# First two MLP chunks normalised, and fc1's weights loaded, inside the neighbourhood attention; late row statistics moved into the MLP

**Profiler page.** The page is one execution under the profiler, slowest core; times in us unless marked ns, Lnnn a source line. Parts: engine busy times, 40 slices in busy tenths (PEclk is TensorE's granted clock), DMA queues, the critical chain, the costliest instruction groups (busy, mean ns, idle before and its releaser), DMA issues. The chain is left out here.

```text
span 966.8 us, 13691 instructions; the slowest of 8 cores (961.3 to 966.8 us)
## 1 busy us (share of the span) xinstructions
PE 862.1 (89%) x4862; PEld 591.7 (61%) x4862; DVE 666.5 (69%) x1326; ACT 494.6 (51%) x831; POOL 337.9 (35%) x313
## 2 busy tenths in 40 slices
PE   6879999999999799999877897499799987777997
PEld 3545555555555678888655786399677765552553
DVE  2568989898986865455796775674652466778775
ACT  3468888788884622223253775353132333413775
POOL 0056666666765001100037873040668032100000
PEclk9789999999999999999998999799899999986999
DMA  5000000000000100000255451400000000000000
GB/s 117 1 1 1 1 0 1 1 1 0 1 1 0 31 0 1 1 1 1 44 134 157 145 156 53 123 2 1 1 1 0 1 1 1 0 1 0 12 12 22
DMA packets 39250, 24.80 MB, mean 26 GB/s; under 512 B 2832, under 2 KB 38288, under 8 KB 39184
## 3 DMA queue, kind: packets, MB, share of 16 engines
q1 hardware_dynamic: 38640, 23.68, 9.2%
q10 hardware_dynamic: 544, 0.26, 0.1%
HBM read 18.68 MB, written 8.91 MB: 29 GB/s over the span
## 5 line engine op out<-in xcount | busy, mean ns | idle before, releaser
L394 POOL TENSOR_TENSOR l_exps_low<-l_exps,l_exps_high 128x512 fp32r<-128x512 f32 x128 | 161.2, 1287 | 74.7 <-ACT l_exps_high L343 74.6
L411 DVE TENSOR_SCALAR_CACHE_REDUCE l_exps<-l_score 128x1024 f32<-128x1024 f32 x128 | 151.4, 1219 | 7.1 <-PE l_score L204 7.0
L331 ACT ACTIVATE l_exps<-l_exps,l_neg_max 128x4096 f32<-128x4096 f32 x32 | 119.0, 3718 | 3.0 <-DVE l_neg_max L416 0.3
L343 ACT ACTIVATE l_exps_high<-l_exps 128x512 fp32r<-128x512 f32 x128 | 75.6, 623 | 53.1 <-PE l_work L227 36.2
L227 PE MATMUL l_value<-l_exps,l_h_scaled 128*128 128x512 f32 x150 | 76.5, 591 | 0.0
L436 DVE TENSOR_TENSOR l_x_ch<-l_x_ch,l_value 128x512 f32<-128x512 f32 x70 | 48.0, 686 | 17.0 <-PE l_value L227 15.8
L79 PE MATMUL l_value<-l_exps_high,l_tok_low 128*128 128x512 f32 x128 | 53.8, 421 | 3.7 <-DVE l_exps_low L868 2.6
L727 ACT ACTIVATE l_plain<-l_energy 128x512 f32<-128x512 f32 x40 | 23.9, 599 | 62.1 <-PE l_energy L616 26.5
L2378 ACT ACTIVATE l_exps<-l_score 128x512 f32<-128x512 f32 (+3 forms) x80 | 40.9, 542 | 28.7 <-PE l_score L2229 21.1
L227 PE MATMUL l_work<-l_exps,l_h_scaled 128*128 128x512 f32 x106 | 55.0, 601 | 0.2 <-ACT l_h_scaled L352 0.2
L79 PE MATMUL l_work<-l_ahead_plane_high,l_ahead_w_low 128*128 128x512 f32 (+1 forms) x120 | 51.7, 430 | 3.7 <-ACT l_exps L2310 3.7
(11 more groups left out here) (312 smaller groups left out, 2197.9 us busy)
## 6 DMA issues: line engine op xcount, KB each, us to landing
l2a_v_tile<-l_v_regions SPq DMA_DIRECT2D x32, 196.0 KB
l_v_regions<-l_v SPq DMA_DIRECT2D x16, 168.0 KB
l_y<-whole_tok_b SPq DMA_DIRECT2D x8, 256.0 KB, 3.5
whole_tok_a<-l_y SPq DMA_DIRECT2D x4, 512.0 KB, 6.1
l_v<-l2a_n_tok SPq DMA_DIRECT2D x8, 256.0 KB
l2b_w_stage<-in_l_w SPq DMA_DIRECT2D x1, 1152.0 KB, 9.0
whole_tok_a<-in_x SPq DMA_DIRECT2D x2, 512.0 KB, 8.1
out<-whole_tok_b SPq DMA_DIRECT2D x4, 256.0 KB, 2.3
```

Of the source, the lines that this page charges most:

```text
L331: act.activation(exps[:, slot, :], exps[:, slot, :], ACT.Exp, bias=neg_max[:, slot:slot + 1], accum_out=total[:, slot:slot + 1]).then_inc( ...
L343: act.activation(exps_high[:, i % HALVES, :], exps[:, t % RING, c * CHUNK:(c + 1) * CHUNK], ACT.Copy).then_inc(exps_high_ready, 1)
L394: pool.tensor_tensor(exps_low[:, i % HALVES, :], exps[:, t % RING, c * CHUNK:(c + 1) * CHUNK], exps_high[:, i % HALVES, :].bitcast(F32), A ...
L411: dve.tensor_scalar(exps[:, slot, q * QUARTER:(q + 1) * QUARTER], score_ps[i % 2][:, :], 1.0, None, ALU.mult, ALU.max, accum_out=quarter_m ...
```

**Timings so far.**

| | before |
|---|---|
| time, median of 3 | 970.2 us (968.88 to 972.22) |
| the profiled execution's own time | 968.71 us |
| its span, slowest core (all: 961.3 to 966.8) | 966.8 us |
| TensorE matmuls busy | 862.1 us (89%) |
| VectorE busy | 666.5 us (69%) |
| ScalarE busy | 494.6 us (51%) |
| GpSimd busy | 337.9 us (35%) |
| mean granted TensorE clock, slowest core | 0.951 of full speed |

**Computes.**

```python
def _L2_conv_ref(x, ...):                      # x: (4, 64, 64, 128)
    def _ln(x, g, b):
        m = jnp.mean(x, axis=-1, keepdims=True)
        v = jnp.mean(jnp.square(x - m), axis=-1, keepdims=True)
        return (x - m) * jax.lax.rsqrt(v + EPS) * g + b
...
    h = x + _neighborhood_attention(_ln(x, ln1_g, ln1_b), qkv_w, qkv_b, rpb, proj_w, proj_b)
    y = _ln(h, ln2_g, ln2_b)
    y = jax.nn.gelu(y @ fc1_w + fc1_b, approximate=False) @ fc2_w + fc2_b   # fc1: 128 -> 512, fc2: 512 -> 128
    return h + y
```

**Modification.**

- In the last rounds of the attention ScalarE takes the square root of the variances of tiles 0 to 11 (instead of a warming Sqrt at the end), and VectorE inverts them and normalises tiles 0 to 7 into the array tok_b, ahead of its last four additions.
- SyncE loads fc1's weights at the attention's end into tiles 24 to 27 of tok_b; the MLP loads only fc2's, for which TensorE waits ahead of down(0).
- The statistics of tiles 16 to 31 leave the attention's end. In the MLP VectorE takes them after it has split chunk 0 and normalised tiles 8 to 11; ScalarE takes the square root for tiles 12 to 31 after chunk 0's Gelus and the copies of chunks 1 and 2; inversion and the rest of the normalising follow.
- GpSimd's additions of fc2's bias, which write tok_b, also wait until chunks 0 and 1 are transposed and fc1's weights are split.

```diff
@@ -898,6 +898,10 @@
 SCALE = float(C // HEADS) ** -0.5
+READY_TILES, FIRST_TILES = 12, 8
+FC1_TILES = slice(24, 28)
+
+
 def region_start(block):
     return min(max(block * SIDE - EDGE, 0), HW - REACH)
@@ -928,7 +932,7 @@
     return bass.AP(first.tensor, first.offset, [list(first.ap[0])] + [list(d) for d in dims])
-def neighbourhood_attention(nc, x, x_stored, x_tok, res, res_mean_var, v_dram, v_regions, early, bias, bias_in, dense, dense_cleared, norm):
+def neighbourhood_attention(nc, x, x_stored, x_tok, res, res_mean_var, v_dram, v_regions, early, bias, bias_in, dense, dense_cleared, norm, w_fc1, fc_in):
@@ -1005,6 +1009,7 @@
         pre_uses.append(("keys", 7))
         LATE = [(16, 24), (24, TILES)]
+        LATE_TILES = TILES - LATE[0][0]
         DVE_TILES, ACT_TILES = 2, 2
         def pieces_until(k):
@@ -1074,6 +1079,10 @@
                 load_values(sp, k)
                 for g in SECOND_SPREAD.get(k, ()):
                     spread_values(sp, g, 1)
+
+            sp.dma_start(x_tok[:, FC1_TILES, :].rearrange("p t c -> p (t c)"), w_fc1).then_inc(fc_in, 16)
+
+            sp.wait_ge(fc_in, 16)
         @block.gpsimd
         def _(pool):
@@ -1326,8 +1335,11 @@
                     act.activation(logits[:, s, :, :], logits[:, s, :, :], ACT.Exp).then_inc(exp_ready, 1)
                 if i >= 3:
                     take_out(i - 3)
-
-            act.activation(warm[:, :], eps[:, :], ACT.Sqrt)
+                if i == UNITS:
+
+                    act.wait_ge(stat_ready, LATE_TILES + READY_TILES)
+                    variance = res_mean_var[:, 0:READY_TILES, 1]
+                    act.activation(variance, variance, ACT.Sqrt, bias=eps[:, 0:1]).then_inc(std_ready, 1)
         @block.vector
         def _(dve):
@@ -1468,7 +1480,7 @@
                 dve.wait_ge(res_stat, 4 * b + 4)
                 dve.sem_inc(waited, 1)
                 for m in range(4):
-                    dve.bn_aggr(res_mean_var[:, 4 * b + m, :], stats[:, 4 * b + m, :])
+                    dve.bn_aggr(res_mean_var[:, 4 * b + m, :], stats[:, 4 * b + m, :]).then_inc(stat_ready, 1)
             for i in range(UNITS + 2):
                 if i < UNITS:
@@ -1482,17 +1494,21 @@
                     if 0 <= i - 3 - PROJECT_AT < 4:
                         res_stats(i - 3 - PROJECT_AT)
                         res_aggregate(i - 3 - PROJECT_AT)
+
+            dve.wait_ge(std_ready, len(LATE) + 1)
+            deviation = res_mean_var[:, 0:READY_TILES, 1]
+            dve.reciprocal(deviation, deviation).then_inc(inverse_std, 1)
+
+            dve.wait_ge(inverse_std, 2 * len(LATE) + 1)
+            for t in range(FIRST_TILES):
+                dve.tensor_scalar(x_tok[:, t, :], res[:, t, :], res_mean_var[:, t, 0:1], res_mean_var[:, t, 1:2], ALU.subtract, ALU.mult)
             add_projected(1, range(4))
-            for b in range(4, 8):
-                res_stats(b)
-            for b in range(4, 8):
-                res_aggregate(b)
 HID = 4 * C
-def mlp(nc, h_tok, mean_var, res, w_fc1, w_fc2, early, ahead):
+def mlp(nc, h_tok, mean_var, res, w_fc2, fc_in, early, ahead):
     F = HID // P
     with ExitStack() as ctx:
@@ -1504,21 +1520,20 @@
         w_stage = mem.sb("w_stage", [P, ahead.STAGE])
         point = n_tok[:, 0:ahead.ROW // C, :].rearrange("p t c -> p (t c)")
         hidden = mem.sb("hidden", [P, 2, F, CHUNK])
-        fc1_w = hidden[:, 1, 0, :]
+        fc1_w = res[:, FC1_TILES, :].rearrange("p t c -> p (t c)")
         fc1_high = mem.sb("fc1_high", [P, HID], F32R)
         fc1_low = mem.sb("fc1_low", [P, HID], F32R)
         fc2_w = mem.sb("fc2_w", [P, F, C])
         col, row, ident = (early.tile[n] for n in ("l2b_cols", "l2b_row", "ident"))
-        std = mem.sb("std", [P, TILES])
+        stats = mem.sb("stats", [P, TILES // 2, 6])
         eps = mem.sb("eps", [P, 1])
         turn_ps = [mem.ps(f"turn{i}", [P, CHUNK]) for i in range(2)]
         hid_ps = [mem.ps(f"hid{i}", [P, CHUNK]) for i in range(3)]
         out_ps = [mem.ps(f"out{i}", [P, CHUNK]) for i in range(2)]
-        const_in = mem.sem("const_in")
         fc1_split = mem.sem("fc1_split")
         res_ready = mem.sem("res_ready")
-        eps_ready, std_ready, inverse_ready, normed = mem.sem("eps_ready"), mem.sem("std_ready"), mem.sem("inverse_ready"), mem.sem("normed")
+        stat_ready, std_ready, inverse_ready, normed = mem.sem("stat_ready"), mem.sem("std_ready"), mem.sem("inverse_ready"), mem.sem("normed")
         turned, n_ready, n_high_ready, n_split = mem.sem("turned"), mem.sem("n_ready"), mem.sem("n_high_ready"), mem.sem("n_split")
         hid_made, hid_ready = mem.sem("hid_made"), mem.sem("hid_ready")
         out_made, out_ready = mem.sem("out_made"), mem.sem("out_ready")
@@ -1527,13 +1542,11 @@
         @block.sync
         def _(sp):
-            for dst, src in ((fc1_w, w_fc1), (fc2_w[:, :, :], w_fc2.rearrange("(f p) c -> p f c", p=P))):
-                sp.dma_start(dst, src).then_inc(const_in, 16)
+            sp.dma_start(fc2_w[:, :, :], w_fc2.rearrange("(f p) c -> p f c", p=P)).then_inc(fc_in, 16)
             ahead.load(sp, w_stage)
         @block.gpsimd
         def _(pool):
-            pool.memset(eps[:, :], EPS).then_inc(eps_ready, 1)
             early.wait(pool)
             for t in ahead.padded:
                 pool.memset(t[:, 0:PW:PW - 1, :].bitcast(F32), 0.0).then_inc(ahead.pads_ready, 1)
@@ -1541,7 +1554,11 @@
             for t in ahead.planes:
                 pool.memset(t[:, :, :, :, :].rearrange("p s k r x -> p (s k r) x")[:, :, 0:PW:PW - 1].bitcast(F32), 0.0).then_inc(ahead.pads_ready, 1)
-            pool.wait_ge(normed, TILES)
+            pool.wait_ge(normed, TILES - FIRST_TILES)
+
+            pool.wait_ge(turned, FIRST_TILES // 4)
+
+            pool.wait_ge(fc1_split, 2)
             for g in range(CHUNKS):
                 pool.tensor_tensor(res[:, 4 * g:4 * g + 4, :], h_tok[:, 4 * g:4 * g + 4, :], row[:, :, :].to_broadcast([P, 4, C]),
                                    ALU.add).then_inc(res_ready, 1)
@@ -1553,9 +1570,12 @@
                 pe.wait_ge(n_ready, g + 1)
-                pe.wait_ge(normed, 4 * g + 4)
+                if 4 * g >= FIRST_TILES:
+
+                    pe.wait_ge(normed, 4 * g + 4 - FIRST_TILES)
+                source = n_tok if 4 * g >= FIRST_TILES else res
                 for m in range(4):
-                    mm = pe.transpose(turn_ps[g % 2][:, m * P:(m + 1) * P], n_tok[:, 4 * g + m, :], ident[:, :])
+                    mm = pe.transpose(turn_ps[g % 2][:, m * P:(m + 1) * P], source[:, 4 * g + m, :], ident[:, :])
                 mm.then_inc(turned, 1)
             def up(g):
@@ -1590,6 +1610,9 @@
                     turn(g + 2)
                 if g + 1 < CHUNKS:
                     up(g + 1)
+                if g == 0:
+
+                    pe.wait_ge(fc_in, 32)
                 down(g)
         @block.scalar
@@ -1599,10 +1622,7 @@
             act.sem_inc(hid_ready, 3)
             early.wait(act)
-            act.wait_ge(eps_ready, 1)
-            act.activation(std[:, :], mean_var[:, :, 1], ACT.Sqrt, bias=eps[:, 0:1]).then_inc(std_ready, 1)
-
-            act.wait_ge(const_in, 32)
+            act.wait_ge(fc_in, 16)
             act.activation(fc1_high[:, :], fc1_w, ACT.Copy).then_inc(fc1_split, 1)
             def copy_turned(g):
@@ -1628,20 +1648,38 @@
                     copy_turned(1)
                 if g + 2 < CHUNKS:
                     copy_turned(g + 2)
+                if g == 0:
+
+                    act.wait_ge(stat_ready, 1 + TILES)
+                    variance = mean_var[:, READY_TILES:TILES, 1]
+                    act.activation(variance, variance, ACT.Sqrt, bias=eps[:, 0:1]).then_inc(std_ready, 1)
         @block.vector
         def _(dve):
             dve.sem_inc(out_ready, 2)
-            dve.wait_ge(std_ready, 1)
-            dve.reciprocal(std[:, :], std[:, :]).then_inc(inverse_ready, 1)
-
-            dve.wait_ge(inverse_ready, 1)
+            dve.memset(eps[:, :], EPS).then_inc(stat_ready, 1)
+
+            def late_stats():
+                for t in range(TILES // 2):
+                    dve.bn_stats(stats[:, t, :], h_tok[:, TILES // 2 + t, :]).then_inc(stat_ready, 1)
+
+                dve.wait_ge(stat_ready, 1 + TILES // 2)
+                for t in range(TILES // 2):
+                    dve.bn_aggr(mean_var[:, TILES // 2 + t, :], stats[:, t, :]).then_inc(stat_ready, 1)
+
+            def invert_deviations():
+
+                dve.wait_ge(std_ready, 1)
+                deviation = mean_var[:, READY_TILES:TILES, 1]
+                dve.reciprocal(deviation, deviation).then_inc(inverse_ready, 1)
+
+                dve.wait_ge(inverse_ready, 1)
             def normalise(start, end):
                 for t in range(start, end):
-                    dve.tensor_scalar(n_tok[:, t, :], h_tok[:, t, :], mean_var[:, t, 0:1], std[:, t:t + 1],
+                    dve.tensor_scalar(n_tok[:, t, :], h_tok[:, t, :], mean_var[:, t, 0:1], mean_var[:, t, 1:2],
```

(14 more changed lines are left out.)

**Effect.** Run time went down by 0.8%.

The changed kernel takes 961.39 us (median of 4, 960.41 to 964.59); the kernel before, run beside it, 969.54 us. The ratio is 0.992, interval 0.9904 to 0.9936: 8.15 us less. The forecast was 961.4.

The account below looks back on a forecast made before the run. The prediction took a chain of hand-overs, not a busy engine, to bound the kernel around the change; up(1) starting 10 us earlier, or 8 at half clock, gave about 8.8: 970.2 - 8.8 = 961.4 us, range 958.2 to 965.4.

Parts of the forecast that it names:

- The MLP begins near 608.4, fc1's split at about 608.5, up(0) near 611.4: At the MLP's begin: start near 608.4 instead of 612.4 us, fc1's split about 608.5, up(0) 8.7 us earlier than before.
- The work moved into the attention has room: At the attention's end: ScalarE idles 2.42 us, fitting a table load and square root; VectorE 6.28 us, fitting eight normalisings.
- Four normalisations, the statistics and a split come before up(1), which starts near 618 at full clock, near 620 at half clock: VectorE ahead of up(1): about 1.1, 4.3 and 1.2 us of work; up(1) 10 us earlier, or 8 at half clock.
- The half-clock case: TensorE's clock falls again in up(0): Gelus end later, up(1) starts near 620, 8 us earlier, or is slowed some 2.5 us.
- The later square root costs two table loads on ScalarE while TensorE works ahead; I count nothing for it: ScalarE in the MLP: the later square root needs two table loads, priced at nothing because TensorE works ahead.
- From up(1) to the end of the MLP it hardly waits: TensorE in the kernel before: hardly any wait after up(1) begins at 628.17 us, so the gain is up(1)'s earlier start.
- The sum: Whole kernel: 10 us gain at full clock and 8 at half clock together give about 8.8 us; 970.2 - 8.8 = 961.4.
- The statistics and the table loads return nearly all of the head start: Strongest counter-case, between the MLP's first chunks: up(1) and up(2) held back at half clock, time stays at 969 us.

**Why the prediction was right, and which of its steps were not.**

Names used here: the MLP works in 8 chunks of four tiles; turn(g) are the transposes of chunk g, up(g) its products with fc1's weights, down(g) those with fc2's.

The main cause of the gain: up(1), the second chunk's first product of the MLP, starts 9.9 us earlier (618.27 for 628.17 us on the profiled core), since three things that stood one behind the other or beside each other at the border of two blocks now lie in idle time of the block before, or behind the first products. Each was put back alone, and the way from the attention's last addition to the last layer's first product with its weights, 77.2 us before and 69.4 us after, was measured:

- The statistics of tiles 16 to 31 back at the attention's end: 74.0 us, 4.6 more. VectorE needs 4.3 us for them, every engine waits at the block's end, and TensorE gets nothing. Inside the MLP VectorE is through with them 0.7 us before ScalarE has the copy that it needs next; where TensorE's clock stays at 2.4 GHz (one core of the changed kernel, and all four when TensorE was kept busy) that copy comes sooner, 7.6 us after the last addition, and up(1) then waits 0.7 us for the statistics, which end at 8.4.
- fc1's load back in the MLP: 73.5 to 73.6 us on three cores, 4.1 more, which is the time from the block's begin until both weights are in; 75.9 us on a fourth, where they came 1.4 to 1.9 us later.
- Normalising the first two chunks back in the MLP: 70.7 to 72.1 us, 1.3 to 2.7 more.

Together these are some 10 to 11.5 us, and yet the way became only 7.8 us shorter. The main reason is that the two losses named below, 2.0 us, stay in all three of these kernels, so the parts are to be held against the 9.9 us at up(1). What is over can be overlap: in the kernel before turn(0) began at 614.66 us, 1.9 us before the weights were in (616.52), so that part of the first normalising was hidden behind the load. No run put two of them back together. That the square root and the inversion for the first tiles moved too was not tried alone.

```profile
614.66 1.09 PE L1558 MATMUL l2b_turn<-whole_ident,l2b_n_tok 128*128 128x128 f32 x4 [7.37 <-DVE l2b_n_tok L1644]
```

Point by point:

- "The MLP begins near 608.4, fc1's split at about 608.5, up(0) near 611.4": 608.2, 608.44 and 611.15 us. Right.
- "The work moved into the attention has room": right. ScalarE's table load and square root and VectorE's eight normalisations left the last copies and additions where they were, within 0.1 us.
- "Four normalisations, the statistics and a split come before up(1), which starts near 618 at full clock, near 620 at half clock": it started at 618.27, and yet TensorE's clock was 0.50 for most of up(0). So the case that was to give 620 came, and gave 618.3. The half-clock case was taken from the kernel before, where the clock stayed low through all of up(0) (5.5 us); here it fell 1 us after up(0) began and was back by the transposes behind it, so that up(0) took 4.5 us. With twelve more transposes to keep TensorE busy, up(0) took 3.0 us and up(1) started 0.9 us earlier, bound by VectorE's statistics. So the path that was forecast is the one at full clock, 6.3 us from up(0) to up(1) where the forecast had 6.6; and the clock cost up(1) 0.9 us, not 2.
- "The later square root costs two table loads on ScalarE while TensorE works ahead; I count nothing for it": wrong, by 1.1 us. ScalarE started chunk 1's Gelus only after both loads and the root, 2.4 us behind up(1)'s begin; fc1's products cycle through three banks, so the fourth had to wait, and down(0) started 3.93 us behind up(1) where it had been 2.86. With the late root left out it was 2.86 again, and the whole way 1.2 us shorter. Each load took 1.28 us here. "ScalarE: Activation LUTs" of the Trainium skill, in What ACT_TABLE_LOAD costs, gives 1283 ns for the load and another 1380 ns of drain; by that the pair would take 5.3 us, an estimate. The trace agrees on the load and shows no such drain: ScalarE's copy ended at 617.70, the load ran from 617.72 to 619.00, and the square root started at 619.01.
- "From up(1) to the end of the MLP it hardly waits": true of before, not of after, and wrong by 0.9 us. From up(2) to the end of down(7) it takes 44.5 us for 43.6. GpSimd's additions wait for the last normalising, which now ends only 0.2 us before up(2) begins, and ended 1.7 us before it in the kernel before, so they run while VectorE prepares the last layer's weights; one instruction there takes 1.90 us for 0.96, and VectorE splits chunk 4 0.66 us too late (0.9 us from start to start). With those additions held back the same four instructions took 3.4 us for 6.0 and that wait was gone (a worse one came later). "SBUF — State Buffer" of the Trainium skill, in SBUF: two separate sides, has VectorE and GpSimd share one pair of ports under an exclusive lock, which a VectorE instruction with two inputs in SBUF needs while GpSimd's reads SBUF; the doubled duration of such instructions, only while GpSimd's additions run, agrees. Why the normalising ends later is not shown: leaving out the late root moved its end by under 0.2 us against up(2), putting the statistics back in the attention not at all, and that eight tiles instead of four are now normalised between the splits of chunks 1 and 2 was not tried alone.
- The sum: 10 us at full clock and 8 at half clock were weighed to 8.8. The measured 8.15 is 9.9 at up(1), less 1.1 for the table loads, less 0.9 for the collision, which leaves 7.9. The half-clock case came, for which 8 was forecast, and it came out only because a clock loss that was priced 1.1 us too high, and 0.8 us by which the rest of the way to up(1) was shorter than forecast, stood in for two losses of 2.0 us that weren't priced at all. That the forecast time was met so closely, 961.4 for 961.39 us, is luck on top: the gain was 0.65 us under 8.8, and the kernel before, run beside it, took 969.54 us and not the 970.2 from which the forecast was counted.
- "The statistics and the table loads return nearly all of the head start": they return 1.1 of 9.9 us, all of it by the table loads at the clock that TensorE had.

**What to carry to other kernels.**

At the border of two blocks all engines wait for the slowest, so work of one engine that the next block doesn't need at once costs its full length there, and may cost little or nothing a few microseconds later behind the next block's first products, as long as another engine there comes last; look for such work, and for loads whose target is already free. Price a moved step by what stands behind it on its own engine: a function that needs another table brings two loads, and they reach the matmuls as soon as the banks between are few. After a shift of one chain, look again at pairs of engines that slow each other, since what used to lie apart may now coincide; holding one of them back can make it worse.

**What the runs showed of the hardware.**

- VectorE and GpSimd at once: on 128x768 fp32 a tensor_scalar in SBUF took 1.64 us beside GpSimd's additions and 0.55 us alone; a two-input instruction 1.90 or 2.02 us beside them and 0.95 or 0.96 alone. GpSimd's own additions of 128x512, with a broadcast row, were spaced 1.4 us apart beside light VectorE work (four in 5.63 us) and 2.3 us in the mean beside VectorE's two-input work (four in 9.11 us).
- The fall to 1.2 GHz can be moved, not just avoided: with twelve more transposes before up(0) it stayed at 2.4 GHz there and fell some 1.5 us into up(1), behind a wait of 2.44 us. One core of the changed kernel had the same wait of 2.44 us ahead of up(1) and kept 2.4 GHz.
- The same load of both weights in the MLP, 0.5 MB in all, let ScalarE start its split 3.7 to 4.2 us after the block's begin on three cores and 5.6 us on a fourth, in the same execution; on that core the last layer's first product with its weights came 2.3 us later, counted from the attention's last addition.
